# Scores and transposed scores of one side each share TensorE, and the exponential is split by side

## The diff under test

The two sides of a step no longer run together. In each half slot TensorE now issues the transposed scores of side 0 with the scores of side 1 of the same step, then the misc step and (in the second half) the product with the values, then the transposed scores of side 1 with the scores of side 0 of the next step. Each side of the transposed scores has its own bank, its own wait and its own exponential of 512 columns, so the counts of `st_ready` and `exps_done` double. ScalarE's misc drain stands between the two exponentials. The misc step now comes ahead of the product with the values, and z's transposition ("x1") moves from slot 10, first half, to slot 9, second half. The maxima stay one reduction of 1024 columns.

```diff
@@ -61,7 +61,7 @@
 RSTD, NMR, CA, SA, GA, GABO = 0, 4, 8, 9, 10, 11
 PV_BANK, MISC_BANK = 6, 7
 XT_BANK, GU_BANK, HT_BANK, Y_BANK = 0, 1, 3, 4
-EXP_AREA = 2
+EXP_BANK = 4
 STEPS = NH * QT // 2
 AHEAD_STEPS = 16
 
@@ -144,10 +144,10 @@
     if not half:
         step = ("count", 0, 1) if (b, k) == COUNT_AT else ("o", s - 2, NS) if r == 1 else {
             2: ("where", b - 3, NB), 3: ("h2T", b - 2, NB), 4: ("v", b + 1, NB), 6: ("score", b - 2, NB),
-            7: ("oT", b - 1, NB), 8: ("y", b - 1, NB), 10: ("x1", b - 1, NB), 11: ("hT", b + 2, NB),
+            7: ("oT", b - 1, NB), 8: ("y", b - 1, NB), 11: ("hT", b + 2, NB),
             12: ("q", b + 2, NB), 14: ("k", b + 2, NB)}.get(k)
     else:
-        step = ("shift", s + 1, NS) if r == 0 else None
+        step = ("shift", s + 1, NS) if r == 0 else ("x1", b - 1, NB) if k == 9 else None
     return step[:2] if step and 0 <= step[1] < step[2] else None
 
 
@@ -484,7 +484,7 @@
                 sp.dma_start(x_a[:, :, :].rearrange("p t d -> p (t d)"), rows_by_four(x[b])).then_inc(xa_loaded, 16)
 
                 if n > 1:
-                    wait(sp, st_ready, lambda n: STEPS * (n - 2), n, d)
+                    wait(sp, st_ready, lambda n: 2 * STEPS * (n - 2), n, d)
                 sp.dma_start(prm_a[:, :], prm_d[b]).then_inc(xa_loaded, 16)
 
             def load_x_r(n, d):
@@ -510,7 +510,7 @@
                     if d is None and n <= 1:
                         sp.wait_ge(ones_stacked, 64)
                     if d is None and n == NB - 1:
-                        sp.wait_ge(st_ready, STEPS * (NB - 2))
+                        sp.wait_ge(st_ready, 2 * STEPS * (NB - 2))
                 wait(sp, split_ready, lambda n: 2 * n + i + 1, n, d)
                 for u, part in enumerate(PART_OF[i]):
                     sp.dma_start(st[n % 2][u:P:SIDE // DK, :, :], parts[:, part, :]).then_inc(stacked[i], 16)
@@ -791,35 +791,50 @@
                     else:
                         misc_step(kind, n, 0, d)
 
+            def looks(b, step):
+                return 0 <= NG * b + step // (2 * GROUP) + 2 < NS
+
+            def score(b, step, side):
+
+                on, i = divmod(step + AHEAD_STEPS, STEPS)
+                j, t, st = i // 4, i % 4, (b + on) % 2
+                rows = slice(SIDE * side, SIDE * side + SHIFT)
+                return pe.matmul(ps[:, 2 * (step % 2) + side, :], q_st[st][rows, j, P * t:P * (t + 1)], k_st[st][rows, j, :],
+                                 start=True, stop=True)
+
+            def transposed_score(b, step, side):
+
+                j, t = step // 4, step % 4
+                rows = slice(SIDE * side, SIDE * side + SHIFT + 2)
+                return pe.matmul(ps[:, EXP_BANK + side, :], k_st[b % 2][rows, j, P * t:P * (t + 1)], q_st[b % 2][rows, j, :],
+                                 start=True, stop=True)
+
             def slot(b, k, d=None):
                     g, hh = divmod(k, GROUP)
-                    s = NG * b + g
-                    exps, looks = 0 <= s < NS, 0 <= s + 2 < NS
-                    j, js, bs = 2 * g + hh // 2, (2 * g + hh // 2 + GROUP) % PAIRS, b + (g + 2) // NG
+                    exps = 0 <= NG * b + g < NS
                     for half in range(2):
-                        t, step = 2 * (hh % 2) + half, 2 * k + half
-                        if looks:
-                            if k == 8 and half == 0:
-                                for i in range(2):
-                                    wait(pe, stacked[i], lambda b: 16 * STACK_DMAS * (b + 2), b, d)
-                            wait(pe, maxes_done, lambda b: STEPS * b + step + AHEAD_STEPS - 1, b, d)
-                            for side in range(2):
-                                rows = slice(SIDE * side, SIDE * side + SHIFT)
-                                mm = pe.matmul(ps[:, 2 * half + side, :], q_st[bs % 2][rows, js, P * t:P * (t + 1)],
-                                               k_st[bs % 2][rows, js, :], start=True, stop=True)
-                            mm.then_inc(scores_ready, 1)
+                        step = 2 * k + half
+
                         if exps:
                             if hh == 0 and half == 0:
                                 wait(pe, shift_stacked, lambda b: 32 * (NG * b + g + 1), b, d)
-                            wait(pe, exps_done, lambda b: STEPS * b + step, b, d)
-                            for side in range(2):
-                                rows = slice(SIDE * side, SIDE * side + SHIFT + 2)
-                                mm = pe.matmul(ps[:, 2 * EXP_AREA + side, :], k_st[b % 2][rows, j, P * t:P * (t + 1)],
-                                               q_st[b % 2][rows, j, :], start=True, stop=True)
-                            mm.then_inc(st_ready, 1)
+                            wait(pe, exps_done, lambda b: 2 * (STEPS * b + step) - 1, b, d)
+                            transposed_score(b, step, 0).then_inc(st_ready, 1)
+                        if looks(b, step):
+                            score(b, step, 1).then_inc(scores_ready, 1)
+                        misc_steps(b, k, half, d)
                         if half:
                             weigh_values(b, g, hh, d)
-                        misc_steps(b, k, half, d)
+
+                        if exps:
+                            wait(pe, exps_done, lambda b: 2 * (STEPS * b + step), b, d)
+                            transposed_score(b, step, 1).then_inc(st_ready, 1)
+                        if looks(b, step + 1):
+                            if step + 1 == STEPS - AHEAD_STEPS:
+                                for i in range(2):
+                                    wait(pe, stacked[i], lambda b: 16 * STACK_DMAS * (b + 2), b, d)
+                            wait(pe, maxes_done, lambda b: STEPS * b + step + AHEAD_STEPS, b, d)
+                            score(b, step + 1, 0)
 
             def weigh_values(b, g, hh, d):
 
@@ -827,7 +842,7 @@
                 if 0 <= s - 1 < NS:
                     gp, bp = (g - 1) % NG, b + (g - 1) // NG
                     if hh == 0:
-                        wait(pe, exps_done, lambda b: 2 * GROUP * (NG * b + g), b, d)
+                        wait(pe, exps_done, lambda b: 4 * GROUP * (NG * b + g), b, d)
                         wait(pe, pv_taken, lambda b: NG * b + g - 1, b, d)
                         if gp == 0:
                             wait(pe, misc_drained, lambda b: at["v", b] + 1, b, d)
@@ -867,7 +882,7 @@
 
 
             pe.wait_ge(map_step, MAP_STEPS)
-            pe.wait_ge(exps_done, STEPS * NB)
+            pe.wait_ge(exps_done, 2 * STEPS * NB)
 
             def turn_rows(m, q, d):
 
@@ -1032,16 +1047,16 @@
                             if s - 4 >= 0:
                                 wait(act, misc_filled, lambda b: at["o", NG * b + g - 4] + 1, b, d)
                             act.copy(o_aug[g % 2][:, :], ps[:, PV_BANK, :]).then_inc(pv_taken, 1)
-                        if 0 <= s < NS:
-                            pair_at = 2 * (hh // 2)
-                            wait(act, st_ready, lambda b: STEPS * b + step + 1, b, d)
-                            act.activation(probs[:, g % 2, pair_at:pair_at + 2, S * t:S * (t + 1)],
-                                           ps[:, 2 * EXP_AREA:2 * EXP_AREA + 2, :], ACT.Exp, scale=SCALE).then_inc(exps_done, 1)
-                        other = misc_at(b, k, half)
-                        if other and other[0] in ("hT", "q", "k", "v", "oT", "y", "h2T"):
-                            misc_drain(*other, d)
-                        elif other and other[0] in ("shift", "o"):
-                            group_drain(other[0], other[1] // NG, other[1] % NG, d)
+                        for side in range(2):
+                            if 0 <= s < NS:
+                                wait(act, st_ready, lambda b: 2 * (STEPS * b + step) + side + 1, b, d)
+                                act.activation(probs[:, g % 2, 2 * (hh // 2) + side, S * t:S * (t + 1)],
+                                               ps[:, EXP_BANK + side, :], ACT.Exp, scale=SCALE).then_inc(exps_done, 1)
+                            other = None if side else misc_at(b, k, half)
+                            if other and other[0] in ("hT", "q", "k", "v", "oT", "y", "h2T"):
+                                misc_drain(*other, d)
+                            elif other and other[0] in ("shift", "o"):
+                                group_drain(other[0], other[1] // NG, other[1] % NG, d)
                     if k == 10 and 0 <= b - 2 < NB:
 
                         wait(act, route_step, lambda b: ROUTE_STEPS * (b - 2) + 14, b, d)
```

## The computation

```
x: 16 batches x 512 tokens x 128;  16 heads of 8
h = layernorm(x) * (1 + ca) + sa                       # ca, sa, ga ... from silu(c) @ wmod
q, k, v = h Wq' + bq, h Wk' + bk, h Wv' + bv
attn = softmax(q k' / sqrt(8));  x = x + ga * ((attn v) Wo' + bo)
h = layernorm(x) * (1 + cb) + sb
top 2 of 8 experts: silu(h wg') * (h wu') wd', weighted;  x = x + gb * that
```

## Baseline

| | |
|---|---|
| median of 3 runs | 1239.93 us (1237.67 to 1243.35) |
| the profiled execution | 1244.86 us; its span on the core 1242.7 us |
| busy PE / DVE / ACT / POOL | 1018.9 / 861.0 / 788.4 / 677.4 us |
| chain that ended last | PE 62%, ACT 15%, issue 7%, DVE 6% |
| chain by line | L835 18%, L1038 13%, L817 12%, L808 8% |

### One profiled run, no edit

One profiled execution on the slowest core, in us unless ns is written; L12 is line 12 of the kernel. 1 busy time (PEld: TensorE's weight loads), 2 busy tenths in 40 slices (PEclk: granted clock), 3 DMA queues, 4 the chain that ended last, 5 costly groups with the idle time before them and its releaser, 6 DMA issues.

```text
span 1242.7 us, 24273 instructions
## 1 busy us (share of the span) xinstructions
PE 1018.9 (82%) x6746; PEld 471.6 (38%) x6747; DVE 861.0 (69%) x1586; ACT 788.4 (63%) x1296; POOL 677.4 (55%) x938
## 2 busy tenths in 40 slices
PE   4778989888888888988888888987777677889880
PEld 2212222322223232322322222231247676778770
DVE  7867878787787887978888787888423343344555
ACT  3367888787777777777787777776754333444440
POOL 6313255573856647485673847543368565555553
PEclk9679999999999999999999999999998889999995
DMA  8312021141212112121121212120122223244565
GB/s 248 80 31 69 16 68 49 53 114 35 79 37 73 48 61 80 33 76 50 52 67 45 78 31 77 39 56 20 50 64 80 65 63 89 74 142 139 147 214 209
DMA packets 98602, 96.32 MB, mean 78 GB/s; under 512 B 21861, under 2 KB 77778, under 8 KB 98514
## 3 DMA queue, kind: packets, MB, share of 16 engines
q1 hardware_dynamic: 89810, 77.34, 22.5%
q0 software_dynamic: 8704, 17.97, 4.3%
HBM read 40.91 MB, written 28.60 MB: 56 GB/s over the span
## 4 chain that ended last, share of the span: by engine, by line
PE 62%; ACT 15%; issue 7%; another core or an unknown queue 6%; DVE 6%; SPq 2%; DMA 1%; DVEq 0%; ACTq 0%; POOL 0%
PE ps L835 18%; ACT probs L1038 13%; PE ps L817 12%; PE ps L808 8%; PE ps L883 6%; PE ps L900 4%; PE ps L892 3%; DVE maxes L1267 2%; PE ps L746 2%; PE ps L742 1%; PE ps L739 1%; PE ps L737 1%; PE ps L767 1%; PE ps L876 1%
## 5 line engine op out<-in xcount | busy, mean ns | idle before, releaser
L1267 DVE TENSOR_REDUCE maxes<-ps 128x2 f32<-128x1024 f32 x512 | 615.4, 1222 | 157.7 <-PE ps L808 142.0
L1038 ACT ACTIVATE probs<-ps 128x1024 f32<-128x1024 f32 x512 | 524.0, 1023 | 179.0 <-PE ps L817 164.3
L817 PE MATMUL ps<-q_st,k_st 64*128 64x512 bf16 x1024 | 201.4, 389 | 103.5 <-ACT probs L1038 97.7
L835 PE MATMUL ps<-probs,v_aug 128*32 128x512 f32 x2048 | 276.2, 612 | 0.8 <-ACT o_aug L1034 0.8
L808 PE MATMUL ps<-k_st,q_st 62*128 62x512 bf16 x1024 | 206.1, 400 | 9.7 <-DVE maxes L1267 8.2
L1493 POOL TENSOR_TENSOR shift_h<-shift_n,one 16x128 bf16<-16x128 f32 x64 | 24.9, 389 | 275.0 <-ACT shift_n L1017 274.8
L1388 DVE COPY probs<-ps 88x256 f32<-88x256 f32 x144 | 60.5, 420 | 156.3 <-PE ps L892 76.8
L1539 POOL DMA_INDIRECT xs_d<-h,rows_o x128 | 125.3, 979 | 35.9 <-issue 35.7
L808 PEld LDWEIGHTS ps<-k_st,q_st 62*128 62x128 bf16 x1024 | 49.5, 93 | 237.4 <-issue 129.2
L817 PEld LDWEIGHTS ps<-q_st,k_st 64*128 64x128 bf16 x1024 | 50.9, 93 | 206.8 <-ACT probs L1038 152.4
L883 PE MATMUL ps<-wg_t,probs 128*128 x288 | 79.1, 358 | 38.1 <-ACT probs L1077 24.5
(11 more groups left out here) (218 smaller groups left out, 1318.0 us busy)
## 6 DMA issues: line engine op xcount, KB each, us to landing
q_st<-q_parts SPq DMA_DIRECT2D x96, 128.0 KB, 2.4
k_st<-k_parts SPq DMA_DIRECT2D x96, 128.0 KB
probs<-ys_d SPq DMA_DIRECT2D x24, 256.0 KB
q_st<-xs_d SPq DMA_DIRECT2D x72, 65.0 KB
k_st<-xs_d SPq DMA_DIRECT2D x72, 65.0 KB
probs<-L_attn_x SPq DMA_DIRECT2D x4, 1024.0 KB, 8.6
x_r<-L_attn_x SPq DMA_DIRECT2D x16, 256.0 KB, 2.7
x_d<-x_s SPq DMA_DIRECT2D x16, 256.0 KB
```

Source lines behind the costliest of these rows:

```text
L817: mm = pe.matmul(ps[:, 2 * EXP_AREA + side, :], k_st[b % 2][rows, j, P * t:P * (t + 1)], q_st[b % 2][rows, j, :], start=True, stop=True)
L835: mm = pe.matmul(ps[VW * i:VW * (i + 1), PV_BANK, :], v_aug[bp % 2][:, hh, GROUP * gp + i, :], probs[:, gp % 2, i, S * hh:S * (hh + 1)], s ...
L1038: act.activation(probs[:, g % 2, pair_at:pair_at + 2, S * t:S * (t + 1)], ps[:, 2 * EXP_AREA:2 * EXP_AREA + 2, :], ACT.Exp, scale=SCALE).t ...
L1267: dve.tensor_reduce(maxes[g % 2][:, :, hh // 2, tile:tile + 1], ps[:, 2 * area:2 * area + 2, :], AX.X, ALU.max).then_inc(maxes_done, 1)
```

## A guess before measuring

The single area for transposed scores was taken to set attention's pace, 1.51 us a step. Removed idle time -179, shorter exponentials +75 and starvation +50 gave -54 us: 1186 us, 8 times in 10 between 1148 and 1232 us.

## Measured

The kernel now needs 2.4% more time.

The changed kernel takes 1270.66 us (median of 10 runs, 1267.29 to 1274.55); the kernel before took 1241.11 us (median of 10) on the same chip. The ratio is 1.0238, with a 95% interval of 1.021 to 1.0267: slower by 29.6 us.

The account below looks back on a forecast made before the run.

Parts of the forecast that it names:

- -179 + 50: Attention, ScalarE: a bank per side removes at most 179 us of idle time; starvation by the value product adds back 50.
- The price of the product between the two sides: TensorE, second halves: the 1.06 us value product starves ScalarE about 0.4 us in 256 slots, 100 us, perhaps half back.
- -54 us: Whole kernel: sum of -179 idle removed, +75 for shorter exponentials and +50 for starvation by the value product.
- The single area sets the pace: Attention: no engine is full; the one area for transposed scores sets 1.51 us a step, 773 us over 512 steps.
- +75 us if nothing overlaps: ScalarE: two exponentials of 512 columns take 1170 ns for 1023 ns, 75 us more over 512 steps.
- Moving z's transposition counts as nothing: Attention: moving z's transposition was counted as no change in time.
- The strongest opposite case (1256 us): Attention: full ScalarE stalls +100, shorter exponentials +75, interlocked waits some +20, against 179 us; slower by over 0.5%: 0.12.
- the starvation of ScalarE at 100 us: Opposite case: value product and misc step between the two sides stall ScalarE in full, +100 us.

## Review

### Why the prediction was wrong

The forecast was 1186 us (1148 to 1232), faster; the kernel took 1270.66 us, slower by 2.4%.

- **The main cause.** ScalarE does not idle less. Over the whole kernel its idle time before the exponentials went from 179.0 to 209.0 us, and the part spent on the matmuls of the transposed scores from 164.3 to 174.6; in batches without stalls it is 0.62 us a slot before and after, and such a batch takes 50.3 us before and 50.6 after. So the gain that was to carry the forecast is missing, and single stalls on top make the loss. From first to last exponential the changed kernel takes 26.0 us more: 17.1 at the turns of ScalarE's loop, 11.0 in slots 7 and 8 of batches 3 to 14, and 2 less in all the rest.
- **The failing step: "-179 + 50", all of ScalarE's idle time goes with the second bank and 50 us come back for the value product.** That is 129 us less idle time, 0.50 us for each of 256 slots; a plain slot, without copy or large drain, lost 0.28 us of it (1.00 to 0.72), a closing one, the fourth of a group, which ends with ScalarE's copy of the value product, gained 0.23 (0.49 to 0.72), slot 9 0.39 (0.83 to 1.22). The price of the product between the two sides was the term that was too small. The prediction took 1.06 us less one exponential of 0.58 us, about 0.4, and halved it for the drains. It left out the pair of matmuls ahead of the product: 0.31 + 1.00 us stand against one exponential of 0.60, and ScalarE idles 0.72 us. Little of that came back as room for the drains: in batch 1 most slots with a drain or a copy still idle 0.58 to 0.78 us, and only slots 7, 11 and 14 less (0.16 to 0.39). The other half of the step, 179 us as removable, counted stalls in it, and was an average: a slot with a copy beside the long exponential had only 0.49 us to give.
- **The -54 us came near in plain slots by luck.** It is 0.21 us for each of 256 slots; 0.17 was measured (3.05 to 2.88). But the terms were -0.50 us idle and +0.29 for the shorter exponentials in the forecast, and -0.28 and +0.11 in the trace: two errors that cancel. "The single area sets the pace" is right in so far as the wait for it shrank; in its place stands a new ring, 0.31 + 1.00 + 0.42 + 1.08 us plus the hand-over.
- **Not in the sum: the turn of the loop.** ScalarE goes through ten batches in a loop of two. With twice the exponentials in the body it stood 2.14 us at a turn, TensorE then idled 2.75 us and ran on at the lower clock: 17.1 us over the 4 turns, where the kernel before had none. With ScalarE's loop alone written out the ratio fell from 1.0238 to 1.0108 and the span from first to last exponential by 13.3 us, about half of the loss (the two ratios are from two sessions; the same edit took 0.5% and 3.6 us off the kernel before, in other slots).
- **Not in the sum: ScalarE's 0.58 us copy of the value product,** once a group. It was hidden before (closing slot 3.11 us, plain 3.05) and is exposed now (3.35, plain 2.88). With the copy moved between the two exponentials the closing slots fell to 2.88 us and the ratio to 1.0116 (1.0058 to 1.0174), though three of the four slots that follow grew by 0.46 us, so that in batches without stalls only some 6 us of 16 batches are gained. With this and the loop written out together the ratio was 1.0013 (0.9986 to 1.004); in the profiled execution 17.9 of the 26.0 us were back. So with both edits the kernel is about as fast as the one before, not faster.
- **The term "+75 us if nothing overlaps" was too large:** the busy time grew by 43.7 us, since exponentials in a row start 0.49 us apart though each record is 0.60 us long.
- **The product's place.** With the product and the misc step both issued behind the transposed scores of both sides the kernel took 1493.22 us (ratio 1.191). In batch 1 plain slots without a drain became longer by 0.18 us (2.88 to 3.06), by the product; most slots with a drain by 0.7 to 1.3 us, because the drain still stands between ScalarE's two exponentials and its misc step now comes last.
- **"Moving z's transposition counts as nothing": wrong in its slot.** Slot 9 rose from 3.05 to 3.47 us. With it put back slot 9 was 2.88 us, but slot 11 rose from 3.35 to between 3.6 and 4.0 us; the span from first to last exponential fell by 2.9 us and the ratio to 1.0164 (1.0115 to 1.0213), which touches the 1.021 to 1.0267 of the changed kernel.
- **The strongest opposite case (1256 us) named the right sign by part of the reason.** It had the starvation of ScalarE at 100 us, which is nearer; the loop turn and the clock were not in it.
- **What stays open.** From batch 3 on, when GpSimd's indirect stores run, slot 7 has a stall in both kernels, and slot 8 a second one in some batches, which comes when these stores have been issued. The changed kernel loses more there (batches 3 to 14: 4.87 + 3.82 us before, 5.36 + 4.25 after, 11 us in all). With GpSimd's normalisation moved ahead of the stores the stall of slot 7 grew from 2.06 to 2.94 us, so that operation is not its cause; leaving the stores out was not tried.

On the turn, the Trainium skill (Runtime: NRT & Kernel Launch, Instruction fetch mechanics) says that a taken branch to a target outside the pages at hand makes the engine wait for a fetch. The 2.14 us of "issue", gone with the loop written out, fit it. So do 75 instruction packets on queue 14 in place of 53, and 60 with ScalarE's loop written out; but the kernel before, which had no gap, went from 53 to 56 by the same edit. No trace here shows the fetch that ScalarE waited for. On the clock, the Trainium skill (TensorE: Matmul & The Clock Gate, Part 1) has TensorE fall to the lower of two levels when idle. The trace agrees: granted 1.00 until 598 us, and 0.72 in the 4 us after the 2.75 us gap.

### What to carry to other kernels

Splitting one long operation into two halves also halves what is in flight: list every slot that has a copy, a drain or a long matmul beside it, and price each kind of slot by itself, not the plain one times the count. An idle time on the page is a sum over such kinds, with stalls in it, and not what a change can take out. Check the terms of a sum and not only the sum: here two wrong ones made a plain slot come out right. More instructions in a loop body can have a price at the turn; look for idle time put down to "issue" there, and for the clock of TensorE after it. When work moves on one in-order engine, move what waits for it on the other engine too: a drain that stays between two exponentials holds up the second one.

### What the runs showed of the hardware that was not expected

- ScalarE stood 2.14 us at the turn of a loop with twice the exponentials, and had no such gap in the kernel before (584.83 to 584.91 us); written out straight, the same instructions ran without a gap.
- VectorE had a gap of 2.23 us at the same turn (1.23 in the kernel before), though its code was unchanged. With ScalarE's loop alone written out it still had one of 2.14 us, which lengthened no slot.
- One stall costs twice: after TensorE's idle time of 2.75 us the granted clock was 0.72 for the next 4 us, and after the stall at the end of slot 7 a product with the values took 1.94 us instead of 1.06, at a granted clock of 0.60 and 0.54 (514 to 518 us). Over the attention the mean granted clock fell from 0.99 to 0.96.
- Around the last of GpSimd's indirect stores (510.59 to 511.54 us) an exponential began 2.45 us after its matmul's start instead of 0.42; ScalarE ran nothing for the last 2.06 us of it.
